# An attention layer with experts: the transposed context made by transposing transfers

**Trace summary.** One profiled execution on the slowest core, in us unless ns is written; L12 is line 12 of the kernel. 1 busy time (PEld: TensorE's weight loads), 2 busy tenths in 40 slices (PEclk: granted clock), 3 DMA queues, 4 the chain that ended last, 5 costly groups with the idle time before them and its releaser, 6 DMA issues.

```text
span 2545.5 us, 59331 instructions
## 1 busy us (share of the span) xinstructions
PE 2336.8 (92%) x16422; PEld 1595.8 (63%) x16423; DVE 1917.9 (75%) x5289; ACT 1468.1 (58%) x2590; POOL 323.7 (13%) x587
## 2 busy tenths in 40 slices
PE   4999999999999999999999999999999999986885
PEld 3467756776577746775677657774677567753553
DVE  5888887888688878888788868877888888865333
ACT  3765575557655675557555765567555755641331
POOL 2130013000320013001300022001300033002002
PEclk8999999999999999999999999999999999989998
DMA  5131103210221013110321022100311023232112
GB/s 193 41 116 64 52 2 120 85 62 6 80 102 64 26 36 120 65 52 1 115 81 64 14 76 107 64 27 29 128 64 52 1 96 128 79 163 104 39 48 70
DMA packets 61457, 180.19 MB, mean 71 GB/s; under 512 B 6912, under 2 KB 34704, under 8 KB 60176
## 3 DMA queue, kind: packets, MB, share of 16 engines
q1 hardware_dynamic: 51152, 146.01, 16.0%
q0 software_dynamic: 10176, 32.51, 3.8%
HBM read 153.30 MB, written 25.20 MB: 70 GB/s over the span
## 4 chain that ended last, share of the span: by engine, by line
PE 75%; issue 8%; ACT 8%; DVE 5%; DMA 1%; another core or an unknown queue 1%; ACTq 1%; SPq 1%; DVEq 0%
PE bank L268 20%; PE bank L270 18%; PE bank L269 18%; PE bank L653 15%; ACT sp L936 6%; PE bank L581 2%; DMA xs_in<-sorted_tokens 1%; DVE pt_lo L1205 1%; ACT pt_hi L944 1%; PE bank L607 1%; DMA qp_lo<-in_L_xattn_Wo_dram 1%; DVE ht_lo L1387 0%; PE bank L537 0%; DVE xn L1075 0%
## 5 line engine op out<-in xcount | busy, mean ns | idle before, releaser
L944 ACT ACTIVATE pt_hi<-bank 128x512 f16<-128x512 f32 (+1 forms) x896 | 505.7, 564 | 631.8 <-PE bank L653 631.5
L1205 DVE TENSOR_TENSOR pt_lo<-bank,pt_hi 128x512 f16<-128x512 f32 (+1 forms) x896 | 580.9, 649 | 178.4 <-ACT pt_hi L944 178.3
L1180 DVE CUSTOM_DVE_ANT_0 sp<-bank,rk_bcast 128x400 f32<-128x400 f32 (+1 forms) x1024 | 562.1, 569 | 34.2 <-PE bank L270 31.5
L653 PE MATMUL bank<-ident,sp 128*128 128x128 f32 (+1 forms) x3328 | 516.4, 275 | 43.5 <-ACT sp L936 43.5
L268 PE MATMUL bank<-pt_hi,ctx_hi 128*128 128x256 f16 (+1 forms) x1664 | 455.5, 274 | 24.4 <-DVE pt_lo L1205 16.7
L936 ACT ACTIVATE sp<-sp,nbias,rq 128x1601 f32<-128x1601 f32 x256 | 438.8, 1714 | 46.9 <-DVE nbias L1198 46.9
L653 PEld LDWEIGHTS bank<-ident,sp 128*128 128x128 f32 (+1 forms) x3328 | 388.3, 141 | 113.0 <-issue 90.4
L270 PE MATMUL bank<-pt_hi,ctx_lo 128*128 128x256 f16 (+1 forms) x1664 | 453.3, 272 | 0.0
L269 PE MATMUL bank<-pt_lo,ctx_hi 128*128 128x256 f16 (+1 forms) x1664 | 453.1, 272 | 0.0
L268 PE MATMUL bank<-ctxt_hi,qp_hi 128*128 128x400 f16 (+1 forms) x1024 | 342.5, 334 | 12.6 <-DVE mx L1180 6.7
L270 PE MATMUL bank<-ctxt_hi,qp_lo 128*128 128x400 f16 (+1 forms) x1024 | 340.7, 333 | 0.0
(11 more groups left out here) (210 smaller groups left out, 3147.6 us busy)
## 6 DMA issues: line engine op xcount, KB each, us to landing
rk_bcast<-keys_inverse_norms SPq DMA_DIRECT2D x128, 800.5 KB, 4.1
split_weights<-xn POOLq DMA_DIRECT2D x54, 256.0 KB, 2.5
w<-split_weights SPq DMA_DIRECT2D x9, 1536.0 KB, 17.9
xn<-_L_ffn_gate_up_proj_dram POOLq DMA_DIRECT2D x32, 256.0 KB, 2.9
ctx_f<-in_ctx_dram SPq DMA_DIRECT2D x8, 768.0 KB
xn<-in_L_ffn_down_proj_dram POOLq DMA_DIRECT2D x16, 256.0 KB, 3.0
sorted_tokens<-zeros SPq DMA_DIRECT2D x23, 128.0 KB, 2.3
xs_in<-sorted_tokens SPq DMA_DIRECT2D x23, 128.0 KB, 2.0
```

The costliest lines, as they stand in the source:

```text
L653: m = pe.transpose(T_BANK[g % 3][0:r, s * SQ + q * P:s * SQ + (q + 1) * P], SP[u][q][:, t * P:t * P + r], ident[:, :])
L944: m = act.activation(pt_hi[0:r, g, w, :], T_BANK[g % 3][0:r, :].rearrange("p (s q) -> p s q", s=2)[:, w, :], ACT.Copy)
L1180: dve.tensor_tensor_reduce(SP[u][q][:, c0:c0 + cn], S_BANK[SCORE_BANK[k]][:, 0:cn], RK[u][:, c0:c0 + cn], 1.0, NEG, ALU.mult, ALU.max, mx4 ...
L1205: m = dve.tensor_tensor(pt_lo[0:r, g, w, :], T_BANK[g % 3][0:r, :].rearrange("p (s q) -> p s q", s=2)[:, w, :], pt_hi[0:r, g, w, :], ALU.s ...
```

**Timings so far.**

| what | value |
|---|---|
| time, median of 3 | 2528.41 us |
| the profiled execution's span | 2545.5 us |
| TensorE busy | 2336.8 us (92%) |
| VectorE busy | 1917.9 us (75%) |
| ScalarE busy | 1468.1 us (58%) |
| TensorE's share of the chain of waits | 75% |
| transfers | 180.19 MB, mean 71 GB/s |

**Computes.**

```python
x = x + tanh(g_xattn[0]) * attention(layernorm(x), ctx, Wq, Wk, Wv, Wo, gq, gk)
x = x + tanh(g_ffn[0]) * experts(layernorm(x), router_w, gate_up_proj, down_proj, ...)

# attention: x (8, 256, 256), ctx (8, 1601, 128), 16 heads of 128
q = rmsnorm((x @ Wq).reshape(B, Sq, H, D), gq)
k = rmsnorm((ctx @ Wk).reshape(B, Skv, H, D), gk)
v = (ctx @ Wv).reshape(B, Skv, H, D)
attn = softmax(einsum('bqhd,bkhd->bhqk', q, k) / sqrt(D))
out = einsum('bhqk,bkhd->bqhd', attn, v).reshape(B, Sq, H * D) @ Wo
```

**Patch.** The splits of the row form of the next batch's context are now made between heads 13 and 14 of the batch before, into `next_hi` and `next_lo`, which share memory with the buffers of q. When the last score of the batch is computed, two transposing transfers write `ctxt_hi` and `ctxt_lo` from them, and when the last context product of the batch is done, two plain transfers move the row form to `ctx_hi` and `ctx_lo`. The steps P and their copies and subtractions go, and so does the split in the query stage. The transposed tiles grow to 1664 columns. For the first batch, the split and the four transfers are in the setup.

```diff
-    CTX_SPLIT = {9: (P, slice(0, FT // 2)), 11: (P, slice(FT // 2, FT)), 13: (LAST, slice(FT, FT + 1))}
+    CTX_PARTS = [(P, slice(0, FT // 2)), (P, slice(FT // 2, FT)), (LAST, slice(FT, FT + 1))]
...
-    PE_LAST = "C0 V C1 D0 P0 C2 D1 P1 C3 D2 P2 C4 D3 C5 D4 P3 C6 D5 D6"
-    ACT_LAST = "H0 H1 P0 H2 P1 H3 P2 H4 H5 P3 H6 O"
-    DVE_LAST = "L0 A L1 P0 L2 P1 L3 P2 L4 L5 P3 L6 O"
+    PE_LAST = "C0 V C1 D0 C2 D1 C3 D2 C4 D3 C5 D4 C6 D5 D6"
+    ACT_LAST = "H0 H1 H2 H3 H4 H5 H6 O"
+    DVE_LAST = "L0 A L1 L2 L3 L4 L5 L6 O"
...
-        q_hi = sb("q_hi", [P, 4, SQ], F16, att)
-        q_lo = sb("q_lo", [P, 4, SQ], F16, att)
-        q_sq = sb("q_sq", [P, 4, SQ], F32, att)
+        qbuf = sb("qbuf", [P, 16 * SQ], F16, att)
+        q_hi = qbuf[:, 0:4 * SQ].rearrange("p (u q) -> p u q", u=4)
+        q_lo = qbuf[:, 4 * SQ:8 * SQ].rearrange("p (u q) -> p u q", u=4)
+        q_sq = qbuf[:, 8 * SQ:16 * SQ].bitcast(F32).rearrange("p (u q) -> p u q", u=4)
+
+
+        next_hi = qbuf[:, 0:NKT * P].rearrange("p (t c) -> p t c", t=NKT)
+        next_lo = qbuf[:, NKT * P:2 * NKT * P].rearrange("p (t c) -> p t c", t=NKT)
...
+            def ctx_transposed(n):
+                sp.wait_ge(next_lo_s, 3 * n + 3)
+                sp.sem_inc(paced_sp, 1)
+                sp.dma_start_transpose(ctxt_hi[:, :].rearrange("p (t k) -> p t k", t=NKT),
+                                       qbuf[:, 0:NKT * P]).then_inc(tp_hi, 16)
+                sp.dma_start_transpose(ctxt_lo[:, :].rearrange("p (t k) -> p t k", t=NKT),
+                                       qbuf[:, NKT * P:2 * NKT * P]).then_inc(tp_lo, 16)
+
+            def ctx_keys_move(n):
+                sp.dma_start(ctx_hi[:, :, :], next_hi).then_inc(ctx_moved, 16)
+                sp.dma_start(ctx_lo[:, :, :], next_lo).then_inc(ctx_moved, 16)
...
+            ctx_transposed(0)
+            ctx_keys_move(0)
             sp.wait_ge(c_done, CONSTS)
...
+                if not last:
+                    sp.wait_ge(s_sc, (b + 1) * H * 8)
+                    ctx_transposed(b + 1)
+                    sp.wait_ge(s_pv, (b + 1) * H * NG + 7)
+                    ctx_keys_move(b + 1)
...
-            def ctx_t(b, c):
-                if c == 0:
-                    pe.wait_ge(ctx_ld, b * 32 + 32)
-                    pe.wait_ge(s_scd, b * H * 8 + 16)
-                elif c == 3:
-                    pe.wait_ge(tp_lo, b * 4 + 1)
-                for t in range(4 * c, min(4 * c + 4, NKT)):
-                    r = KROWS[t]
-                    m = pe.transpose(bank[c % 3][:, (t - 4 * c) * P:(t - 4 * c) * P + r], ctx_f[0:r, t, :],
-                                     ident[0:r, 0:r])
-                m.then_inc(tp_ps, 1)
...
             def keys(b, last_head=None):
-                pe.wait_ge(tp_lo, b * 4 + 4)
+                pe.wait_ge(s_scd, b * H * 8 + 16)
+                pe.wait_ge(tp_hi, b * 16 + 16)
+                pe.wait_ge(tp_lo, b * 16 + 16)
...
+                        pe.wait_ge(ctx_moved, 32 * b + 32)
...
+            def next_ctx_hi(n):
+                act.wait_ge(ctx_ld, n * 32 + 32)
+                for r, w in CTX_PARTS:
+                    act.activation(next_hi[0:r, w, :], ctx_f[0:r, w, :], ACT.Copy).then_inc(next_hi_s, 1)
...
+            act.wait_ge(next_clear, 1)
+            next_ctx_hi(0)
             for b in range(B):
...
-            def ctx_t_hi(b, c):
-                c1 = min(KV, (c + 1) * 512)
-                act.wait_ge(tp_ps, b * 4 + c + 1)
-                act.activation(ctxt_hi[:, c * 512:c1], bank[c % 3][:, 0:c1 - c * 512], ACT.Copy).then_inc(tp_hi, 1)
...
+                act.wait_ge(ctx_moved, 32 * b + 32)
...
-                    if h in CTX_SPLIT:
-                        r, w = CTX_SPLIT[h]
-                        act.wait_ge(ctx_ld, b * 32 + 32)
-                        act.wait_ge(s_pv, b * (H * NG) + NG)
-                        act.activation(ctx_hi[0:r, w, :], ctx_f[0:r, w, :], ACT.Copy).then_inc(ctx_split, 1)
...
+                    act.wait_ge(rq_ps, b * H + H + 4)
+                    next_ctx_hi(b + 1)
...
-            def ctx_t_lo(b, c):
-                c1 = min(KV, (c + 1) * 512)
-                dve.wait_ge(tp_hi, b * 4 + c + 1)
-                dve.tensor_tensor(ctxt_lo[:, c * 512:c1], bank[c % 3][:, 0:c1 - c * 512], ctxt_hi[:, c * 512:c1],
-                                  ALU.subtract).then_inc(tp_lo, 1)
...
+            def next_ctx_lo(n):
+                for i, (r, w) in enumerate(CTX_PARTS):
+                    dve.wait_ge(next_hi_s, 3 * n + i + 1)
+                    if i == 0:
+                        dve.memset(next_lo[LAST - 1:P, FT, :], 0.0).then_inc(next_clear, 1)
+                    if i == 2:
+                        dve.wait_ge(next_clear, n + 2)
+                    dve.tensor_tensor(next_lo[0:r, w, :], ctx_f[0:r, w, :], next_hi[0:r, w, :], ALU.subtract
+                                      ).then_inc(next_lo_s, 1)
...
+            next_ctx_lo(0)
+            dve.wait_ge(next_lo_s, 3)
+            dve.sem_inc(ctx_free, 1)
...
-                dve.wait_ge(ctx_lo_s, b * 3 + 3)
-                dve.sem_inc(ctx_free, 1)
...
+                    next_ctx_lo(b + 1)
+                    dve.wait_ge(next_lo_s, 3 * b + 6)
+                    dve.sem_inc(ctx_free, 1)
```

More of the change, by code:

```diff
@@ L140, in flamingo_layer @@
         ctx_lo = sb("ctx_lo", [P, NKT, P], F16, att)
-        ctxt_hi = sb("ctxt_hi", [P, KV], F16, att)
-        ctxt_lo = sb("ctxt_lo", [P, KV], F16, att)
+        ctxt_hi = sb("ctxt_hi", [P, NKT * P], F16, att)
+        ctxt_lo = sb("ctxt_lo", [P, NKT * P], F16, att)
         xn = sb("xn", [P, 4, DM], F32, att)
@@ L224, in flamingo_layer @@
         ctx_ld, ctx_free, xn_ready = map(sem, ("ctx_ld", "ctx_free", "xn_ready"))
-        tp_ps, tp_hi, tp_lo = map(sem, ("tp_ps", "tp_hi", "tp_lo"))
+        next_clear, next_hi_s, next_lo_s, ctx_moved = map(sem, (
+            "next_clear", "next_hi_done", "next_lo_done", "ctx_moved"))
+        tp_hi, tp_lo = sem("ctxt_hi_landed"), sem("ctxt_lo_landed")
         kn_ps, kn_sq, kn_sum = map(sem, ("kn_ps", "kn_sq", "kn_sum"))
@@ L230, in flamingo_layer @@
         rk_ld = [sem("rk_loaded0"), sem("rk_loaded1")]
-        prep_chain, max_chain, den_chain, ctx_split = map(sem, (
-            "prep_chain", "max_chain", "den_chain", "ctx_hi_done"))
+        prep_chain, max_chain, den_chain = map(sem, ("prep_chain", "max_chain", "den_chain"))
         s_sc, s_scd, s_nb, s_exp, s_tr, s_hi, s_lo, s_pv, s_oh, s_ol, s_vo, s_acc = map(sem, (
@@ L247, in flamingo_layer @@
         w_loaded, w_chain, w_stored = map(sem, ("w_loaded", "w_chain", "w_stored"))
-        paced_dve, paced_pe, paced_pool = sem("paced_dve"), sem("paced_pe"), sem("paced_pool")
-        w_hi_s, gate_s, q_sq_s, rkt_c, ctx_lo_s = map(sem, ("w_hi_done", "gate_tanh", "q_squared", "rkt_copied", "ctx_lo_done"))
+        paced_dve, paced_pe, paced_pool, paced_sp = map(sem, ("paced_dve", "paced_pe", "paced_pool", "paced_sp"))
+        w_hi_s, gate_s, q_sq_s, rkt_c = map(sem, ("w_hi_done", "gate_tanh", "q_squared", "rkt_copied"))
         rk_guess, rq_guess, rq_sum, rq_t, pool_chain, xt_ps, xt_hi_s, xt_lo_s, wk_th = map(sem, (
@@ L558, in keys @@
                 key_tile(b, FT, LAST)
-            for c in range(4):
-                ctx_t(0, c)
             keys(0)
@@ L694, in head @@
                             vo(h - 1)
-                        elif kind == "P" and not last:
-                            ctx_t(b + 1, i)
                 for k in range(8):
@@ L897, in keys @@
                 squares(FT, LAST)
-            for c in range(4):
-                ctx_t_hi(0, c)
             keys(0)
@@ L954, in head @@
                             exps(h + 1, 1 - u, i)
-                        elif kind == "P" and not last:
-                            ctx_t_hi(b + 1, i)
                         elif kind == "O":
@@ L1046, in _ @@
             setup(dve.memset(ssk[:, :, :], 1.0))
+            dve.memset(qbuf[:, 0:2 * NKT * P], 0.0).then_inc(next_clear, 1)
             dve.wait_ge(ld["small"], 64)
@@ L1117, in ln_aggregate @@
                     dve.bn_aggr(mv[:, t, :], stats[:, t, :]).then_inc(ln_aggr, 1)
-            for c in range(4):
-                ctx_t_lo(0, c)
+            next_ctx_lo(0)
+            dve.wait_ge(next_lo_s, 3)
+            dve.sem_inc(ctx_free, 1)
             keys(0)
@@ L1162, in batch @@
                     qp_rest(h, h % 4)
[L1163 to L1167, removed]
                     if last:
@@ L1243, in head @@
                             add_head(h - 1)
-                        elif kind == "P" and not last:
-                            ctx_t_lo(b + 1, i)
                 for k in range(2, 8):
```

**Outcome.** Slower: a run takes 0.79% more time than it did.

| | before | after |
|---|---|---|
| time, median | 2528.11 us (2526.72 to 2529.36, 4 runs) | 2549.45 us (2541.67 to 2550.06, 4 runs) |
| ratio | | 1.0079, 95% interval 1.0064 to 1.0094 |
| profiled execution's span | 2545.5 us | 2540.1 us |
| TensorE busy | 2336.8 us | 2326.7 us |
| end of the last context product | 2262.8 us | 2280.3 us |

The kernel is slower by about 21 us. The spans say the opposite, so they can't be used whole: behind the last context product (the last exponentials times the context) the profiled execution of before took 283 us to its last instruction, and the seven other profiled executions of this case took 260 to 264. The traces are therefore compared up to the last context product, where before ends at 2262.8 us and after at 2280.3 us, 17.5 us later.

What follows compares the result with a forecast made beforehand. TensorE was taken as the bound, busy 92% of the span with 75% of the chain of waits. Terms -12 + 12 - 2 + 5 gave 3 to 4 us more: 2532 us, range 2516 to 2562.

Steps and rivals of the forecast that it cites:

- The stall: Between heads 13 and 14, the split delays the first pt_lo and stalls TensorE about 1.8 us per batch, 12 over seven.
- The last head without the old transposes: Last head of seven batches: without transposes, copies and subtractions, some 1.7 us saved per batch, 12 us over seven.
- Boundary and middle cancel: 12 us saved in seven last heads equal 12 us lost to the split between heads 13 and 14.
- The query stage: Split leaves the query stage, where TensorE hid nearly all of it: 0.3 us per batch back, 2 us.
- The setup: Before the first key product: a 6 us transfer pair replaces part of a 4.4 us chain; about 4 us more, rounded to 5.
- Hidden transfers between batches: At a batch boundary, some 12 us from the last score product hide a transfer pair of 6 us.
- one of 16 us or more: Transfer pair showing 4 us at seven boundaries and 10 more at the start: 2570 us or worse, chance 0.15.
- The way to the other side: Heads 13 and 14 absorb the split in VectorE's gaps, 12 us stay saved: 2519 us; chance of faster overall 0.27.

**Why the prediction was right or wrong.**

The prediction was 2532 us, slower as the likeliest side, with a range of 2516 to 2562 us. The direction and the range held. The middle was 17 us too low, as the predicted rise was 4 us and the measured one 21.

The main cause of the measured outcome is the split of the next batch's context (three copies on ScalarE, three subtractions on VectorE) between heads 13 and 14. It keeps VectorE from the pt_lo (the lo part of the transposed exponentials) that head 14's first context product waits for, and TensorE stands 2.10 us in each of seven batches, with its clock at half for some 3 us behind that in three or four of them. With the split of those batches left out and transfers of the same number and size kept, the kernel took 2526.65 us instead of 2548.01; with the same split in the idle gaps of head 14 it took 2529.92 us.

- **The stall, named rightly and mis-sized.** The prediction's words: "That stalls TensorE by about 1.8 us per batch, 12 us over seven." The step to head 14 grew by 2.3 us where the clock stayed up and by 3.95 us where it fell, 21.0 us over the seven batches of one trace and 22.7 in the other. This is the step that failed. It counted the copies and subtractions, but neither VectorE's memset and its wait for its own subtractions nor the clock. With the memset and the wait moved out of the way the idle time was 1.47 us, the clock stayed up, the step grew by 1.6 us, close to the 1.8, and the time fell to 2537.28 us.
- **The last head without the old transposes: right, and smaller.** There TensorE works in turns with ScalarE and VectorE, and the transposes with their copies and subtractions leave it. 1.7 us per batch, 12 in all, were expected; 1.2 us per batch came, 8.5 in all (11.56 to 10.35 us for the last head's step). Part of the gap is arithmetic: 8.65 us less six steps of 1.2 us is 1.45 us, or 10 us over seven batches. "Boundary and middle cancel" fell with these two: -8.5 against +21.0.
- **The query stage: about half of it shown.** 2 us were to come back with the split gone from it. The eight stages are 2.2 us shorter together, but so are those of the kernel before with the split merely added between heads 13 and 14, which still has the old one in its query stages. Of the 2.2 us, 1.7 are in the one stage in which before's clock was at 0.50 for 6.8 us. Only the last batch's stage is 0.9 to 1.3 us shorter in all six traces without that split, and not in the one with it.
- **The setup: right.** 5 us were expected for it. The first key product is 3.3 to 5.2 us later in the five traces with this setup. The pair of transposing transfers took 6.2 us against an estimate of 6. (Its 852 KB are thousands of bytes; in the profile's unit, in which the broadcast has 800.5 KB, they are 832.) The keys stage behind it is 1.6 us longer, for the clock is at 0.50 after 9.97 us of idle time, but with the old setup one other trace took 2.2 us more there too, so this part is not shown to be the change's.
- **Hidden transfers between batches: right.** A pair of about 6 us was to hide behind the rest of the last head, and one of 16 us or more, which would show, was given 0.15. At the first boundary the pair was issued from 325.26 us, had landed by 331.6 us and was first needed at 339.44. The room was put at 12 us; from 317.50 to 331 us it is 13.5, so a pair of 16 us would have shown 2.5 us there and not 4.
- **The way to the other side.** That heads 13 and 14 would absorb the split did not happen as it was placed, and in the gaps it did. With the copies and subtractions there the time was even so 2529.92 us, not 2519, since the last head then gains 0.7 us instead of 1.7 and the setup has to be paid.
- **Not in the sum:** 0.2 us more in the step from head 0 to head 1 and up to 0.3 us more in a later keys stage, 2.6 us in all. Both are also in the kernel with the split left out (1.5 and 1.7 us) and in that with the split alone and no transposing transfers (2.0 and 0.8 us); they were not explained.

**What to carry to other kernels.**

Before work that must be done "sometime" goes between two stages, ask which engine's next result the bottleneck waits for there. 2 us of VectorE work ahead of the first product of a head cost all of its length and more, and the same work at the end of that head, where VectorE waited for the result of an exponential, cost 0.3 to 0.5 us. An engine's wait for its own results or a small memset in such a place is not small: 0.63 us of idle time less per batch gave 10.7 us. A transfer that hides seven times out of eight is still paid once in the setup, where TensorE stood 9.97 us; here that was 3.3 to 5.2 us of the 8.5 us won. And before a difference of 1 or 2 us between stages of two traces is put down to the change, compare the granted clock in both: it differed here in the first keys stage and in one query stage, and neither difference was shown to come from the change.

**What the runs showed of the hardware.**

- **The clock after a short stall.** After 2.10 us of idle time ahead of head 14, TensorE's granted clock fell from 1.00 to 0.50 in 12 of 21 cases (three, four and five of seven in three traces). It fell between 0.1 us before work began again and 1.2 us after, and for about 3 us; after 1.47 us at the same place it fell in none of 14. The idle time was the same 2.10 us whether it fell or not, so its length alone does not decide. Nor does it take one long stall: with the split in the gaps of head 14 the clock fell once in a head 15, at 607.4 us, among idle times of 0.60, 0.55 and 0.40 us.
- **Transposing transfers within the core's memory.** 416 KB of fp16, the first of a pair, land 4.9 us after issue (the median of eight), and the issue of one holds the sync queue for 1.45 to 2.15 us; a plain move of the same tile lands in 2.7 to 3.2 us between batches. The pair, 832 KB or 852 thousand bytes, took 6.2 us in the setup to the product that waited for it, which is 137 GB/s with the latency in it, and 6.3 us to its landing at the first boundary. "Advanced Engine Details and Errata" of the Trainium skill, in "X-Bar Transpose (TRN2)", says that such transfers are as fast as regular ones and names 350 to 400 GB/s; at this size and with this layout the measurement is well below that, and it decides.
